# Attention, then a mixture-of-depths layer: split weights made one stage earlier, a store's wait and mask gathers moved

### What is the reference?

```python
xn = layernorm(x)                                   # x: 8192 x 512
out = x + infini_attention(xn) + ffn(xn)            # 16 heads, segments of 64 tokens

def ffn(x):                                         # x: the normalised rows
    weights = (x @ router_w)[..., 0] + router_b[0]
    topv, topi = jax.lax.top_k(weights, 1024)
    sel_idx = jnp.sort(topi[:, :1023], axis=1)      # the chosen tokens
    x_sel, pos_sel, w_sel = ...                     # rows, positions, router weights
    m_sel = m[sel_idx][:, sel_idx]                  # the mask, gathered both ways
    hn = rmsnorm(x_sel, ln1)
    q, kk = rope(heads(hn @ wq), pos_sel), rope(heads(hn @ wk), pos_sel)
    v = heads(hn @ wv)
    o = softmax(q @ kk.T / sqrt(32) + m_sel) @ v @ wo
    x1 = x_sel + o
    x2 = x1 + gelu(rmsnorm(x1, ln2) @ w1) @ w2
    proc = x2 * w_sel[..., None]
    ...                                             # scattered to the chosen rows
```

### What was edited?

The low part of the query weights and both parts of the value weights are made in the last half of the attention, in buffers (`side`) that both stages share: ScalarE copies the value weights after its last copy of that stage, VectorE subtracts before each of its last two output additions. The clamped indices `cidx` and the first two gathers of positions move into the attention stage too. SyncE no longer awaits the landing of the last store; GpSimd does, before the third gather of rows. In the projection block the first statistics and scaling come ahead of the rest of the index arithmetic, the second tile's scaling ahead of the key rotation of the first, and the units of the mask are spread over tiles 1 to 6 (2, 3, 3, 3, 3, 2) in place of 1 to 7 (2, 2, 3, 3, 2, 2, 2). In the MLP the last group of matmuls signals after each of its two tiles in place of once.

```diff
@@ infini_attention
-        wk = (query_high, sb("wk_low", [P, G, D], F32R)[:, :, :])
-        wv, wo = [(sb(f"{n}_high", ...), sb(f"{n}_low", ...)) for n in ("wv", "wo")]
+        wk = (query_high, side[2][:, :, :])
+        wv = (side[0], side[1])
+        wo = (sb("wo_high", [P, G, D], F32R), sb("wo_low", [P, G, D], F32R))
@@ sync
-            store(NB, 2 * NB - 1, 1, "OUT1")
-
-            sp.wait_ge(s_od, 32 * NB)
+            moved(sp, "OUT1", NB)
+            sp.dma_start(out_t[2 * NB - 1], xu[:, (NB - 1) % 2, 1, :]).then_inc(s_od, 16)
@@ gpsimd, behind the gather of the first rows
+            pool.wait_ge(s_ci, 1)
+            for q in range(EARLY):                      # EARLY = 2
+                pool.indirect_dma_start(pos[:, q:q + 1], None, positions,
+                                        bass.IndirectOffsetOnAxis(ap=cidx[:, q:q + 1], axis=0)).then_inc(s_pos0, 16)
@@ scalar, last(m)
                 a_t(NB, 1, 1)
+                next_high(VALUE)
@@ vector, accept(m)
                     dve.sem_inc(s_idx, 1)
+                    link(dve.tensor_scalar(cidx[:, :], idx[:, :], float(C - 1), None, ALU.min))
+                    dve.sem_inc(s_ci, 1)
@@ vector
-            def next_low():
-                dve.wait_ge(s_ch, 1)
-                dve.tensor_tensor(key_low, next_raw[KEY], key_high.bitcast(F32), ALU.subtract).then_inc(s_cl, 1)
+            def next_low(n):
+                high, low = ((key_high, key_low), (query_high, side[2][:, :, :]), (side[0][:, :, :], side[1][:, :, :]))[n]
+                dve.wait_ge(s_ch, n + 1)
+                dve.tensor_tensor(low, next_raw[n], high.bitcast(F32), ALU.subtract).then_inc(s_cl, 1)
@@ vector, last(m, p)
                 low_a(NB, m * 2 + 1, 1, 1)
+                next_low(QUERY)
                 out_rows(m, m * 2, p, 0)
+                next_low(VALUE)
                 out_rows(NB, m * 2 + 1, p, 1)
@@ feed_forward
-            places_of = ((), (0, 1), (0, 1), (0, 1, 2), (0, 1, 2), (0, 1), (0, 1), (0, 1))
+            places_of = ((), (0, 1), (0, 1, 2), (0, 1, 2), (0, 1, 2), (0, 1, 2), (0, 1), ())
@@ gpsimd
-                pool.wait_ge(s_ci, 1)
-                for q in range(FIRST):
-                    places(q)
-                for q in range(1, Q):
-                    rows(q)
+                for q in range(1, 3):
+                    rows(q)
+                pool.wait_ge(s_od, 16 * (x.shape[0] // P))
+                for q in range(3, Q):
+                    rows(q)
+                pool.wait_ge(s_ci, 1)
                 for q in range(FIRST, Q):
                     places(q)
@@ scalar
-                value_high()
                 high_h(0)
@@ vector
-                link(dve.tensor_scalar(cidx[:, :], idx[:, :], float(C - 1), None, ALU.min))
+                moments(0, 1)
+                scaled(0)
                 link(dve.tensor_scalar(c2[:, 0, :], cidx[:, :], 2.0, None, ALU.mult))
                 dve.tensor_scalar(c2[:, 1, :], cidx[:, :], 2.0, 1.0, ALU.mult, ALU.add).then_inc(s_ci, 1)
-                moments(0, 1)
-                scaled(0)
                 low_h(0)
-                query_low()
-                value_low()
                 angles(0)
                 moments(1, 2)
+                scaled(1)
                 roots(0)
                 turns(0)
                 for t in range(Q):
                     turned(t, KEY)
-                    if t + 1 < Q:
+                    if 0 < t < Q - 1:
                         scaled(t + 1)
@@ tensor, project(t, n): the waits for the split weights are gone
@@ mlp, tensor
-                ins.then_inc(s_y, 1)
+                    if n == U * PAIRS - 1 or q == QU - 1:
+                        ins.then_inc(s_y, 1)
@@ mlp, vector, final(u)
-                dve.wait_ge(s_y, (u + 1) * PAIRS)
                 dve.wait_ge(s_rest, (u + 1) * QU)
                 for q in range(u * QU, u * QU + QU):
+                    dve.wait_ge(s_y, (u + 1) * PAIRS + (q - u * QU if u == U - 1 else 0))
```

More of the change, by code:

```diff
@@ L40, in infini_attention @@
 def infini_attention(nc, x, wqT, wkT, wvT, woT, beta, router_w, router_b, wq_d, wk_d, wv_d, out, ident, inv, thr, idx,
-                     held, xs2, xs, ln, ln1):
+                     held, xs2, xs, ln, ln1, side, cidx, pos, s_od, s_pos0, positions, C):
     T, D = x.shape
@@ L67, in infini_attention @@
     ROUND = 12582912.0
+    EARLY = 2
     STEPS = [(28, 7)] + [(b, 15) for b in range(24, -1, -4)]
@@ L84, in infini_attention @@
         wq = (key_high, key_low)
-        wk = (query_high, sb("wk_low", [P, G, D], F32R)[:, :, :])
-        wv, wo = [(sb(f"{n}_high", [P, G, D], F32R), sb(f"{n}_low", [P, G, D], F32R)) for n in ("wv", "wo")]
+        wk = (query_high, side[2][:, :, :])
+        wv = (side[0], side[1])
+        wo = (sb("wo_high", [P, G, D], F32R), sb("wo_low", [P, G, D], F32R))
         rw = xs[:, 0, :]
@@ L243, in infini_attention @@
         s_as = sem("s_as")
-        s_od = sem("s_od")
+        s_ci = sem("s_ci")
         s_of = sem("s_of")
@@ L474, in next_high @@
                 act.wait_ge(s_cw[n], 16)
-                copy((key_high, query_high)[n], next_raw[n]).then_inc(s_ch, 1)
+                copy((key_high, query_high, side[0][:, :, :])[n], next_raw[n]).then_inc(s_ch, 1)
             def xT(m, name, k):
@@ L910, in last @@
                 offer(m - CHOICE)
-                next_low()
+                next_low(KEY)
                 out_rows(m, m * 2 - 1, pn, 1)
@@ L1372, in feed_forward @@
 def feed_forward(nc, x, maskT, positions, router_w, router_b, wo_d, w1_d, w2_d, ln2, ident, inv, thr, idx,
-                 held, xs2, xs, ln, out, cols_dram):
+                 held, xs2, xs, ln, out, cols_dram, split, side, cidx, pos, s_od, s_pos0):
     D = x.shape[1]
@@ L1403, in feed_forward @@
         above = sb("above", [P, Q])
-        cidx = sb("cidx", [P, Q], U32)
         l1 = ln
@@ L1425, in feed_forward @@
         with ExitStack() as c1:
[L1427 to L1430, removed]
+            high = [weight(held, HIGH[KEY], G), weight(held, HIGH[QUERY], G), side[0]]
+            low = [weight(held, LOW, G), side[2], side[1]]
             rw = sb("rw2", [P, D], c=c1)
@@ L1435, in feed_forward @@
             mrow = x1T[:, 2:4, :]
-            pos = sb("pos", [P, Q], I32, c=c1)
             posf = sb("posf", [P, Q], c=c1)
@@ L1463, in feed_forward @@
             s_xg = [sem(f"s_xg{q}", c1) for q in range(Q)]
-            s_pos = [sem("s_pos0", c1), sem("s_pos1", c1)]
+            s_pos = [s_pos0, sem("s_pos1", c1)]
             s_ci = sem("s_ci", c1)
@@ L1470, in feed_forward @@
             s_st = sem("s_st", c1)
-            s_low = sem("s_low", c1)
             s_rs = sem("s_rs", c1)
             s_rw = sem("s_rw", c1)
-            s_high = sem("s_high", c1)
             s_ang = sem("s_ang", c1)
@@ L1598, in stacks @@
                            .then_inc(s_kt, 1)
-                def value_high():
-                    act.activation(vhigh[:, :, :], raw[1], ACT.Copy).then_inc(s_high, 1)
-                value_high()
                 high_h(0)
@@ L1703, in scaled @@
                                              op0=ALU.subtract, op1=ALU.mult).then_inc(s_hn, 1)
[L1705 to L1710, removed]
                 def low_h(t):
@@ L1812, in project @@
                         w_ = low[n] if hw else high[n]
[L1813 to L1816, removed]
                         for c in range(G):
@@ L1862, in feed_forward @@
         up = Up(nc, ctx, KS, QS, xs2, x1T, Sp, w1_d, w2_d)
+        split.close()
         with ExitStack() as c2_:
@@ L2517, in build @@
         ln = ctx.enter_context(nc.sbuf_tensor("ln", [P, x.shape[1]], F32))
+        split = ctx.enter_context(ExitStack())
+        side = [split.enter_context(nc.sbuf_tensor(f"side{n}", [P, x.shape[1] // P, x.shape[1]], F32R, side="right"))
+                for n in range(3)]
+        cidx = ctx.enter_context(nc.sbuf_tensor("cidx", [P, K // P], U32))
+        pos = ctx.enter_context(nc.sbuf_tensor("pos", [P, K // P], I32))
+        s_od = ctx.enter_context(nc.semaphore("s_od"))
+        s_pos0 = ctx.enter_context(nc.semaphore("s_pos0"))
         infini_attention(nc, x, wqT, wkT, wvT, woT, beta, router_w, router_b, wq, wk, wv, out, ident, inv, thr, idx,
-                         held, xs2, xs, ln, ln1)
+                         held, xs2, xs, ln, ln1, side, cidx, pos, s_od, s_pos0, positions, maskT.shape[0])
         feed_forward(nc, x, maskT, positions, router_w, router_b, wo, w1, w2, ln2, ident, inv, thr, idx,
                      held, xs2, xs, ln,
-                     out, cols_dram)
+                     out, cols_dram, split, side, cidx, pos, s_od, s_pos0)
 def weight(held, n, chunks):
```

### What does the profiler show before the change?

How to read it: one execution, slowest core, us unless ns; L and a number is a source line. 1 busy time by engine, 2 the same in 40 slices (tenths; PEclk the granted TensorE clock), 3 DMA queues, 4 the chain that set the end, 5 groups by cost and what they waited for, 6 DMA issues and landing times. The chain is left out here.

```text
span 1943.6 us, 72290 instructions
## 1 busy us (share of the span) xinstructions
PE 1848.5 (95%) x32348; PEld 1567.1 (81%) x32348; DVE 1445.2 (74%) x3477; ACT 875.7 (45%) x1494; POOL 148.7 (8%) x179
## 2 busy tenths in 40 slices
PE   6999999999999999999999999879899999879998
PEld 5888888888888888888888888657677777667997
DVE  6888788888887777787777777667588788876222
ACT  4443334343434443444434343325588787764110
POOL 2000000000000000000000000041100000001000
PEclk9999999999999999999999999879999999999999
DMA  4111211121121112111111110236500000015000
GB/s 147 47 46 58 73 52 46 58 74 52 46 74 52 36 36 61 43 36 40 59 41 36 47 51 30 95 95 183 164 26 12 13 12 23 13 41 161 17 12 22
DMA packets 65139, 108.45 MB, mean 56 GB/s; under 512 B 4720, under 2 KB 25216, under 8 KB 64832
## 3 DMA queue, kind: packets, MB, share of 16 engines
q1 hardware_dynamic: 59056, 84.69, 14.0%
q0 software_dynamic: 5776, 19.15, 3.2%
HBM read 59.26 MB, written 27.26 MB: 45 GB/s over the span
## 5 line engine op out<-in xcount | busy, mean ns | idle before, releaser
L1083 PE MATMUL proj<-xnT_high,held 128*128 128x256 f32 x1536 | 235.2, 288 | 3.3 <-DVE xnT_low L782 2.4
L1083 PEld LDWEIGHTS proj<-xnT_high,held 128*128 128x128 f32 x1536 | 203.6, 191 | 9.2 <-DVE xnT_low L782 2.9
L444 POOL TENSOR_TENSOR xs<-xs 128x512 f32<-128x512 f32 x63 | 80.9, 1285 | 1170.0 <-DVE xs L885 1170.0
L1083 PE MATMUL proj<-xnT_low,held 128*128 128x256 f32 x1024 | 163.7, 281 | 0.0
L2088 DVE CUSTOM_DVE_ANT_0 Sm<-Sp,held 128x1023 f32<-128x1023 f32 x128 | 155.5, 1216 | 8.0 <-DVE xs L2076 2.0
L1986 ACT ACTIVATE Sm<-Sm,least 128x1023 f32<-128x1023 f32 x128 | 146.7, 1146 | 14.1 <-DVE least L2088 13.3
L1083 PEld LDWEIGHTS proj<-xnT_low,held 128*128 128x128 f32 x1024 | 140.1, 190 | 0.0
L2141 PE MATMUL Sp<-KS,held 128*128 128x512 f32 x256 | 94.4, 451 | 29.9 <-DVE least L2088 25.6
L506 ACT ACTIVATE Pq<-Pq 128x1024 f32<-128x1024 f32 x63 | 66.9, 1062 | 123.4 <-DVE Pq L848 123.3
L486 ACT ACTIVATE QT<-proj 128x512 f32<-128x512 f32 x64 | 38.1, 595 | 182.4 <-PE proj L1083 182.4
L2038 DVE COPY PTs<-Tp 128x512 f32<-128x512 f32 x128 | 88.3, 690 | 29.7 <-PE Tp L2153 29.2
(11 more groups left out here) (343 smaller groups left out, 4341.2 us busy)
## 6 DMA issues: line engine op xcount, KB each, us to landing
VS<-DV SPq DMA_DIRECT2D x64, 264.0 KB, 3.9
xs<-in_x SPq DMA_DIRECT2D x32, 512.0 KB, 4.8
out_rows<-xs SPq DMA_DIRECT2D x64, 256.0 KB, 2.0
mask_columns<-x1T SPq DMA_DIRECT2D x16, 512.0 KB, 5.2
xs<-in_w SPq DMA_DIRECT2D x16, 512.0 KB, 3.8
xe<-in_x SPq DMA_DIRECT2D x15, 512.0 KB, 3.5
QT<-in_wqT SPq DMA_DIRECT2D x1, 1024.0 KB, 6.5
KT<-in_wkT SPq DMA_DIRECT2D x1, 1024.0 KB, 9.4
```

The lines of the kernel that those rows point to most:

```text
L444: pool.tensor_tensor(Ass[k], T1s[k], T2s[k], ALU.add).then_inc(s_as, 1)
L1083: ins = pe.matmul(bank[:, g * BT:g * BT + BT], w[hw][:, c, o:o + P], xnT[hx][:, c, :], start=n + c == 0, stop=n == 2 and c == G - 1)
```

### How long did it take before?

| what | us |
|---|---|
| median of 3 runs (lowest to highest) | 1944.22 (1940.25 to 1946.42) |
| the profiled execution, its own time | 1945.36 |
| its span in the trace | 1943.6 |
| busy: TensorE matmul, VectorE, ScalarE, GpSimd | 1848.5, 1445.2, 875.7, 148.7 |

### What happened to the run time?

Faster: a run takes 0.54% less time than it did.

The kernel takes 1932.47 us (1929.51 to 1937.69, 9 runs) against 1942.86 us (1940.07 to 1948.08, 9 runs) for the kernel before beside it: a ratio of 0.9946, 95% interval 0.9934 to 0.9959, or 10.4 us, with 8.0 to 12.8 us inside the interval. The two profiled executions lie further apart than the medians, 1943.6 and 1928.0 us of span; 2.9 us of that are there ahead of the moved subtractions (the last low part of the attention's result starts at 1267.79 before and at 1264.92 after).

The account below looks back on a forecast made before the run. TensorE was taken to set the pace between three seams, with VectorE the chain at the first. The terms, 4.5 + 0.5 - 0.7 + 0.7 + 1.5 + 1.3 = 7.8 us, gave 1936.4 us, range 1932.0 to 1940.5.

Parts of the forecast that it names:

- the landing of the last store: Before the next block's first statistics: the store's landing is part of a 2.69 us gap; likeliest saving 0.7 us.
- index arithmetic: Ahead of the first statistics in the projection block: moving it gives another 0.5 us.
- the second tile's scaling: Projection block, 0.75 us moved in front of the key rotation: returns about 0.7 us, its old place being a wait for ScalarE.
- the mask units: Last projection tile: two units of 1.04 us leave TensorE's order; 1.5 of 2.1 us counted as gained.
- the split: VectorE's chain at the projection block's head: two subtractions of 2.34 and 2.28 us move into waits, saving about 4.5 us.
- The end: Last scatter of the kernel: starts at about 1937.87, no longer behind the first at 1939.15, saving 1.3 us.
- The way to be slower: Four tiles with three mask units saturate the DMA engines, each stretching 3 us: about 1948 us; slower given 0.04.

### Why was the prediction right, and which terms were mis-sized?

Forecast were 1936.4 us (1932.0 to 1940.5) and 7.8 us gained; measured were 1932.47 us and 10.4. The direction and the places were right, the sum was short, and the time lies only 0.5 us inside the lower end of the range. No errors cancelled: the terms that were off, those of the mask units and of the store above all, were too small.

The main cause of the gain is two terms of about the same size. One is the split of the query and value weights (two subtractions of about 2.3 us each), moved off VectorE's chain at the head of the projection block into waits for TensorE. The other is the mask units, which no longer run into the last tile. With the split alone put back, the kernel took 1937.81 us and lost about half of its gain (ratio to the kernel before 0.9974 in place of 0.9946), and the last tile came 4.58 us later after the block's start. With the old spread of the mask units alone put back, it took 1939.68 us and lost about as much (0.9977), and the passage from the last tile's key projection to the first product with the values grew by 4.83 us. By the times alone each loss is known to some 3 us only (an estimate from the intervals of the ratios), and the two add up to more than the whole gain; the stretches in the traces size them more closely.

- **The split, forecast at 4.5 us: right.** Both subtractions fit into the two waits. The forecast's reason, that VectorE and not TensorE is the chain there, was tested by putting them back: 4.93 us to the first key rotation, 4.58 us to the last tile. The forecast called VectorE almost gapless from the normalised rows on; there is one gap, of 1.84 us for ScalarE, but it lies ahead of the two subtractions and does not touch the term.
- **The second tile's scaling brought ahead of the key rotation, forecast at a loss of 0.7 us: right.** With the split put back and the scaling left ahead, the stretch from the first statistics to the first rotation took 16.09 us against 15.51 in the kernel before, 0.58 more. The index arithmetic, also in this stretch now, adds nothing to it: from the first statistics to the first low part it is 3.54 us against 3.53 (1279.76 and 1282.83 are where that part starts).
- **The index arithmetic, forecast at 0.5 us:** it no longer stands ahead of the first statistics; the rows of before put it at 0.49 us (1278.81 to 1279.30), and no run took it alone.
- **The landing of the last store, forecast at 0.7 us: too small.** I split the gap of 2.69 us between the landing and the block's end at a guess. With SyncE's wait for it put back alone the gap is 2.48 us against 0.95: 1.53 us for the landing.
- **The mask units, forecast at 1.5 us: the term that was far too small, 4.8 us as measured.** In the tile itself only 0.96 us came back, since TensorE then waits for VectorE's stacked queries, as forecast. But I counted TensorE's order and not what hangs on the last unit: its columns are stored, then GpSimd gathers mask rows from them, and a gather issued so late held the end of the projection block. Issued at 1398.20 and landing 4.5 us later, it kept the next block from starting until 1404.24, 2.5 us after ScalarE's last copy. With the old spread put back and this gather issued behind the block's end instead, the gap from ScalarE's end to the first score was 0.54 us, in place of 2.58 with the old spread alone. So 2.0 us were lost at the block's end. Another 1.5 to 1.8 us were lost behind it, where the scores ran at a granted clock of 0.50 after a gap of 3.3 to 3.4 us and run at 1.00 after one of 1.2; no run changed the clock by itself.
- **The end, forecast at 1.3 us: right.** From the start of the last group of matmuls to the last scatter 9.42 us in place of 10.91: 1.5 us, of which 0.2 are a shorter group of TensorE. This is read from the two traces; no run took it alone.
- **The way to be slower, four tiles with three mask units each that stretch by 3 us, did not come about.** The first of them takes 14.7 us, as it did with two units, and the others 13.5, as tiles with three did before (key projections at 1307.33, 1322.05, 1335.56, 1349.06 and 1362.57); and the stretch from the first statistics to the last tile is the same with either spread (102.64 and 102.50 us).

The terms as measured, 4.6 + 0.5 - 0.6 + 1.5 + 1.0 + 2.0 + 1.8 + 1.5, come to 12.3 us. That is close to the 12.7 us by which the two profiled executions differ behind the point where the moved subtractions begin, but near the upper end of what the timed runs allow (8.0 to 12.8). A profile is one execution, so how much of the difference from 10.4 is chance stays open.

### What carries over to other kernels?

At a passage between stages, ask of every engine what its last act is and when it lands, not only when it is issued: here a gather that nobody read yet held all engines, and behind the longer gap the next stage began at the lower clock. Work for the next stage is free where the chain's engine waits for another one, if each piece is shorter than its wait. To price a gap with two causes, put one of them back alone; a guess at the shares was off by a factor of two here. A median over two transfers can be the time of neither.

### What did the runs show of the hardware?

GpSimd's gather of 128 rows of 4 KB landed 4.2 to 4.5 us after its issue at the end of the projection block, and 6.9 to 7.3 us after it beside the first loads of the next block. The Trainium skill ("DMA: Bandwidth & Descriptors", Anatomy of one DMA, the GpSimd path) fits a DMA issued by GpSimd by 2.0 us and the bytes over 436 GB/s, which gives 3.2 us as an estimate for these 512 KB; the traces do not agree, and they decide.

The block of the program with a late gather did not end before that gather had landed, although no instruction waited for it there; it ended about 1.5 us after the landing. A store issued by SyncE was not awaited in that way: in the kernel after, it is issued at 1272.52 and lands 2.0 us later, and the next block starts at 1273.40.
